# Eleven products on a constant tile at the head, the last product in two column halves, and orders laid anew, in a four-layer graph network kernel

## The edit

Five things: GpSimd fills a 128x512 float16 tile with ones first of all, and TensorE multiplies it by itself eleven times into a bank that nothing reads yet. The last row tile of the last sample is made after the first, in two column halves of 256 in two banks, each added and stored apart. TA goes before MR, and the five quarters made ahead are PF0 to PF2, PS0, PS1. VectorE starts with the statistics of sample a and does BR later. The rest of all orders is laid anew, and the counts of semaphores follow.

```diff
+WARM = (5, 6)
 ORDER = {
     "load": """
-        a0X W0A W0Q0 W1Q0 W0Q1 W1Q1 b0X W5LX0 W5LX1 W0M1 W1M1 W5LX2 W3M0 W3M1 W4M0 W4M1 W2M0 W2M1 W5M0 W5M1 W5LX3
+        a0X W0A W0Q0 W1Q0 W0Q1 W1Q1 b0X W0M1 W1M1 W3M0 W3M1 W5LX0 W2M0 W2M1 W4M0 W4M1 W5M0 W5M1 W5LX1 W5LX2 W5LX3
...
     "pe": """
-        W0MR W0TA W3PF0 W3PF2 W3PS0 W3PS2 a0QA a0AH0 a0AH1 W3PF1 W3PS1 a0QK W3PR0 W3PR1 W3PR2 W3PR3 a0AT0 a0AT1 a0AT2
-        a0AT3 W1MR W4PR0 W2MR a0OT W4PR1 W4PR2 W4PR3 b0AH0 b0QA a1T b0AH1 a1G0 b0QK a1G1 a1L0 a1L1 b0AT0 b0AT1 b0AT2
...
+        W0WU0 W0WU1 W0TA W0MR W3PF1 W3PF0 W3PF2 W3PS0 W3PS1 a0QA a0AH0 a0AH1 W3PR0 a0QK W3PR1 W3PS2 W3PR2 W3PR3 a0AT0
+        W1MR a0AT1 a0AT2 a0AT3 W4PR0 a0OT W2MR W4PR1 W4PR2 W4PR3 a1T b0QA b0AH0 b0AH1 a1G0 b0QK a1G1 a1L0 a1L1 a1GG
...
     "act": """
-        W0C W0BH0 W0BH1 a0H0 a0H1 W0AD W0EX a0N0 a0N1 a0QK a0AH0 a0AH1 b0N0 b0N1 b0H0 b0H1 a0UV W3CO0 a0EV0 a0EV1
...
+        W0C a0N0 a0H0 W0BH0 a0N1 W0AD a0H1 a0QK a0AH0 W0BH1 a0AH1 W3CO0 a0UV a0EV0 a0EV1 a0EH0 W3CO1 b0N0 W3CO2 a0EH1
...
     "dve": """
-        W0BR0 a0BS0 a0BS1 a0ST W0MF W0SC W0AD a0H0 a0H1 b0BS0 b0BS1 b0ST a0QM W5MX0 W0BR1 a0AH0 a0AH1 a0Q b0H0 W5MX1
-        W5MX2 b0H1 W2MX1 W2MX0 a0E0 a0E1 a0E2 a0E3 W1MX0 W1MX1 W1MF a0E4 W3MX0 W3MX1 a0RS W2MF W1SC a0OM0 a0OM1 W6MX0
...
+        a0BS0 a0BS1 a0ST W0MF W0SC a0H0 W0BR0 W0AD a0H1 a0QM b0BS0 b0BS1 b0ST a0AH0 a0AH1 W0BR1 a0Q W2MX1 W5MX0 W2MX0
+        a0E0 a0E1 W1MX1 W1MX0 W1MF a0E2 a0E3 a0E4 W1SC W3MX0 a0RS a0OM0 a0OM1 W3MX1 W5MX1 W2MF W1LO1 W2SC a0X0 W1FA
...
+        def ends_last(s, j, layer):
+            return (s, j, layer) == (1, PAIRS - 1, 3)
+        def y_columns(s, j, layer, nt):
+            if ends_last(s, j, layer) and nt == CT - 1:
+                return [slice(0, N // 2), slice(N // 2, N)]
+            return [slice(0, N)]
+        def y_bank(s, nt, columns):
+            return bank[s][nt + int(columns.start > 0)]
...
-                    pe.wait_ge(vl_done[s], vl_done.at(j, 2 * li + 1))
-                    product(1, 0, 0, start=True)
-                    product(1, 1, 0)
+                    if not ends:
+                        pe.wait_ge(vl_done[s], vl_done.at(j, 2 * li + 1))
+                        product(1, 0, 0, start=True)
+                        product(1, 1, 0)
                 else:
                     pe.wait_ge(vl_done[s], vl_done.at(j, 2 * li + 2))
-                    for nt in range(CT):
-                        product(nt, 0, 1, stop=True).then_inc(y_ps[s], 1)
+                    product(0, 0, 1, stop=True).then_inc(y_ps[s], 1)
+                    for columns in y_columns(s, j, layer, 1):
+                        if ends:
+                            product(1, 0, 0, start=True, columns=columns)
+                            product(1, 1, 0, columns=columns)
+                        product(1, 0, 1, stop=True, columns=columns).then_inc(y_ps[s], 1)
...
+            def warm_up(s, j, k, n):
+                if n == 0:
+                    pe.wait_ge(pool_made, 1)
+                for _ in range(WARM[n]):
+                    pe.matmul(bank[0][0][:], warm_tile[:, 0:P], warm_tile, start=True, stop=True)
...
+                    for n, columns in enumerate(y_columns(s, j, 3, ct)):
+                        act.wait_ge(x4_done[s], x4_done.at(j, ct + n + 1))
+                        act.dma_start(out_dram[2 * j + s][:, ct, columns], xs[s][:, ct, columns]).then_inc(x_stored[s], 16)
...
+                for n, columns in enumerate(y_columns(s, j, layer, nt)):
+                    dve.wait_ge(y_ps[s], y_ps.at(j, (0 if layer == 1 else 4) + nt + n + 1))
+                    dve.scalar_tensor_tensor(xs[s][:, nt, columns], y_bank(s, nt, columns)[:, columns], v_unscale[:, li:li + 1],
+                                             xs[s][:, nt, columns], ALU.mult, ALU.add).then_inc(done[s], 1)
...
+                pool.memset(warm_tile, 1.0).then_inc(pool_made, 1)
                 pool.memset(ident[:], 0.0).then_inc(pool_made, 1)
```

More of the change, by code:

```diff
@@ L45 @@
     "load": """
-        a0X W0A W0Q0 W1Q0 W0Q1 W1Q1 b0X W5LX0 W5LX1 W0M1 W1M1 W5LX2 W3M0 W3M1 W4M0 W4M1 W2M0 W2M1 W5M0 W5M1 W5LX3
-        W6LX0 W6LX1 W6LX2 W6LX3 A0X W4VO0 W4VO1 W4LX0 W4LX1 W4LX2 W4LX3 W3BC B0X W5LS0 W5LS1 W5LS2 W5LS3 W6LS0 W6LS1
+        a0X W0A W0Q0 W1Q0 W0Q1 W1Q1 b0X W0M1 W1M1 W3M0 W3M1 W5LX0 W2M0 W2M1 W4M0 W4M1 W5M0 W5M1 W5LX1 W5LX2 W5LX3
+        W6LX0 A0X W6LX1 W4VO0 W4VO1 W6LX2 W6LX3 W4LX0 W4LX1 W4LX2 W4LX3 W3BC B0X W5LS0 W5LS1 W5LS2 W5LS3 W6LS0 W6LS1
         W6LS2 W6LS3 W4LS0 W4LS1 W4LS2 W4LS3""",
@@ L49 @@
     "pe": """
-        W0MR W0TA W3PF0 W3PF2 W3PS0 W3PS2 a0QA a0AH0 a0AH1 W3PF1 W3PS1 a0QK W3PR0 W3PR1 W3PR2 W3PR3 a0AT0 a0AT1 a0AT2
-        a0AT3 W1MR W4PR0 W2MR a0OT W4PR1 W4PR2 W4PR3 b0AH0 b0QA a1T b0AH1 a1G0 b0QK a1G1 a1L0 a1L1 b0AT0 b0AT1 b0AT2
-        b0AT3 a1GG b0OT a1GL a1V0 a1TG a1V1 a1RL a1TL a1V2 a1V3 b1T a1KT b1G0 a1Y0 a1Y1 b1G1 b1L0 b1L1 b1GG b1GL a2S
-        b1RL b1TG b1TL b1V0 b1V1 b1V2 b1V3 b1KT A0AH0 A0QA b1Y0 b1Y1 A0AH1 B0QA a3T B0AH0 B0AH1 A0QK b2S a3G0 a3G1
-        a3L0 a3L1 B0QK a3GG b3T a3GL b3G0 b3G1 b3L0 b3L1 b3GG a3TG a3RL b3GL a3TL a3V0 a3V1 a3V2 a3V3 b3TL a3KT b3RL
@@ L55 @@
[L55 to L59, removed]
@@ L60 @@
-    "act": """
-        W0C W0BH0 W0BH1 a0H0 a0H1 W0AD W0EX a0N0 a0N1 a0QK a0AH0 a0AH1 b0N0 b0N1 b0H0 b0H1 a0UV W3CO0 a0EV0 a0EV1
[L62 to L73, removed]
@@ L74 @@
-    "dve": """
-        W0BR0 a0BS0 a0BS1 a0ST W0MF W0SC W0AD a0H0 a0H1 b0BS0 b0BS1 b0ST a0QM W5MX0 W0BR1 a0AH0 a0AH1 a0Q b0H0 W5MX1
-        W5MX2 b0H1 W2MX1 W2MX0 a0E0 a0E1 a0E2 a0E3 W1MX0 W1MX1 W1MF a0E4 W3MX0 W3MX1 a0RS W2MF W1SC a0OM0 a0OM1 W6MX0
[L77 to L90, removed]
@@ new lines @@
+        W0WU0 W0WU1 W0TA W0MR W3PF1 W3PF0 W3PF2 W3PS0 W3PS1 a0QA a0AH0 a0AH1 W3PR0 a0QK W3PR1 W3PS2 W3PR2 W3PR3 a0AT0
+        W1MR a0AT1 a0AT2 a0AT3 W4PR0 a0OT W2MR W4PR1 W4PR2 W4PR3 a1T b0QA b0AH0 b0AH1 a1G0 b0QK a1G1 a1L0 a1L1 a1GG
+        b0AT0 b0AT1 b0AT2 b0AT3 a1GL b0OT a1TL a1V0 a1RL a1TG a1V1 a1V2 a1V3 b1T b1G0 a1KT b1G1 a1Y0 a1Y1 b1L0 b1L1
+        b1GG A0QA b1GL a2S A0AH0 b1RL b1TL b1TG b1V0 b1V1 b1V2 b1V3 b1KT A0AH1 a3T b1Y0 A0QK B0QA b1Y1 B0AH0 B0AH1
+        a3G0 a3G1 B0QK b2S a3L0 a3L1 a3GG b3T a3GL b3G0 b3G1 b3L0 b3L1 b3GG a3RL a3TG b3GL a3TL a3V0 a3V1 b3TG a3V2
@@ new lines @@
+        a3V3 b3RL a3KT b3V0 b3TL b3V1 a3Y0 a3Y1 b3V2 b3V3 A0AT0 b3KT A0AT1 A0AT2 A0AT3 b3Y0 b3Y1 A0OT B0AT0 B0AT1
+        B0AT2 B0AT3 A1T B0OT A1G0 A1G1 A1L0 A1L1 A1GG A1GL A1V0 B1T A1TL A1RL A1TG A1V1 A1V2 A1V3 A1KT B1G0 A1Y0 A1Y1
+        B1G1 B1L0 B1L1 A2S B1GL B1GG B1V0 B1V1 B1RL B1TG B1TL A3T B1V2 B1V3 B1KT A3G0 B1Y0 B1Y1 A3G1 A3L0 A3L1 B2S
+        A3GL A3GG A3V0 A3V1 A3TL B3T A3RL A3TG B3G0 B3G1 B3L0 B3L1 A3KT B3GG B3GL A3V2 B3V0 B3TG B3TL B3RL B3V1 A3V3
+        B3V2 B3V3 B3KT A3Y0 A3Y1 B3Y0 B3Y1""",
@@ new lines @@
+    "act": """
+        W0C a0N0 a0H0 W0BH0 a0N1 W0AD a0H1 a0QK a0AH0 W0BH1 a0AH1 W3CO0 a0UV a0EV0 a0EV1 a0EH0 W3CO1 b0N0 W3CO2 a0EH1
+        a0EV2 a0EV3 W3CO3 W0EX a0EH2 a0EH3 W1HI1 W2HI1 a0OM0 a0OM1 W1HI0 W2HI0 a0AT0 a0AT1 b0H0 W4CO0 W3HI1 b0H1 b0N1
+        a1N0 W4CO1 W4CO2 a1N1 W4CO3 a1T0 b0QK a1T1 b0AH0 b0AH1 W3HI0 a1G0 b0UV a1G1 b0EV0 b0EV1 b0EH0 b0EV2 b0EV3
+        b0EH1 b0EH2 b0EH3 W0SH a1L0 a1L1 b0OM0 b0OM1 a1CG a1CL b0AT0 b0AT1 a1EG b1N0 b1N1 a1V0 b1T0 b1T1 a1V1 a1KL
+        a1KT A0N0 A0N1 b1G0 b1G1 B0N0 A0H0 A0H1 W5HI0 B0N1 B0H0 W5HI1 a2N0 b1L0 b1L1 a2H0 a2H1 A0QK a2N1 W5HI2 W5HI3
+        b1CL b1CG B0H1 b1EG W6HI1 A0AH0 b1KL W6HI0 a3N0 a3N1 b1V0 b1KT b1V1 A0AH1 a3T0 W6HI2 a3T1 W6HI3 B0QK A0UV
+        W4HI0 B0AH0 B0AH1 A0EV0 b2H0 b2N0 b2H1 b2N1 a3G0 a3G1 A0EH0 W4HI1 B0UV b3N0 a3L0 a3L1 b3N1 b3T0 B0EV0 b3T1
+        W4HI2 A0EV1 W4HI3 A0EH1 b3G0 b3G1 a3CG a3CL b3L0 A0EV2 A0EV3 b3L1 B0EV1 b3CL A0EH2 b3CG a3EG a3KL a3V0 a3V1
+        B0EH0 a3KT b3EG b3KL a3ST B0EV2 B0EV3 B0EH1 b3V0 b3V1 A0EH3 B0EH2 B0EH3 b3KT A0OM0 A0OM1 A0AT0 A0AT1 A1N0 A1N1
+        B0OM0 B0OM1 A1T0 A1T1 b3ST B0AT0 B0AT1 A1G0 A1G1 A1L0 A1L1 B1N0 B1N1 A1CG A1CL A1EG A1KL B1T0 B1T1 A1KT A1V0
+        A1V1 A2H0 B1G0 B1G1 A2H1 A2N0 B1L0 A2N1 B1L1 B1CL B1CG A3N0 A3N1 B1EG B1KL A3T0 A3T1 B1KT B1V0 B1V1 A3G0 B2H0
+        B2N0 B2N1 B2H1 A3G1 A3L0 A3L1 A3CL A3CG B3N0 B3N1 B3T0 B3T1 A3KL A3EG B3G0 B3G1 B3L0 A3V0 B3L1 B3CL B3CG A3KT
+        B3EG B3V0 A3V1 B3KL B3KT B3V1 A3ST B3ST""",
@@ new lines @@
+    "dve": """
+        a0BS0 a0BS1 a0ST W0MF W0SC a0H0 W0BR0 W0AD a0H1 a0QM b0BS0 b0BS1 b0ST a0AH0 a0AH1 W0BR1 a0Q W2MX1 W5MX0 W2MX0
+        a0E0 a0E1 W1MX1 W1MX0 W1MF a0E2 a0E3 a0E4 W1SC W3MX0 a0RS a0OM0 a0OM1 W3MX1 W5MX1 W2MF W1LO1 W2SC a0X0 W1FA
+        a0X1 a1BS0 a1BS1 a1ST b0H0 b0H1 W5MX3 W1LO0 W3LO1 W5MX2 W2LO0 W2LO1 a1T0 b0QM a1T1 W6MX0 b0AH0 b0AH1 W3LO0 b0Q
+        W6MX1 W6MX2 A0BS0 A0BS1 a1G0 a1G1 b0E0 W6MX3 W4MX0 b0E1 b0E2 b0E3 W4MX1 a1DG b0E4 A0ST a1L0 a1L1 b0RS b0OM0
+        b0OM1 W4MX3 W4MX2 W3MF a1DL b0X0 b0X1 b1BS0 b1BS1 b1ST a1RW a1RL a1BG a1V0 b1T0 b1T1 B0BS0 a1K a1V1 B0BS1 a1KT
```

(56 more changed lines are left out.)

## What the kernel has to compute

```python
def layernorm(x): m, v = x.mean(-1), x.var(-1); return (x - m) / sqrt(v + 1e-5)

# x: (32, 256, 512) float32, adj: (256, 256) symmetric, about 3% filled
h = relu(layernorm(x)); x = x + L0(h, adj)   # q, k rows; att = softmax(leaky(q + k)); relu(adj @ (h @ att.T) + bm)
h = relu(layernorm(x)); x = x + L1(h, adj)
h = relu(layernorm(x)); x = x + L2(h)        # (adj * adj).T @ h + bias
h = relu(layernorm(x)); x = x + L3(h, adj)   # as L1, with weights of its own

def L1(h, mask):
    z_l, z_g, v = h @ W_lang.T, h @ W_grav.T, h @ W_V.T
    zn = z_l / norm(z_l)
    A_l = relu(zn @ zn.T) * not_eye
    A_g = exp(-dist2(z_g, z_g) / (2 * sigma**2)) * not_eye
    K = w * row_normal(A_l * mask) + (1 - w) * row_normal(A_g * mask)
    return (K @ v) @ W_O.T
```

## Where the time went without the edit

| | |
|---|---|
| time, median of 3 | 296.37 us (295.8 to 296.81) |
| the profiled execution's own time | 295.27 us |
| its span on core 0 / spans of all cores | 293.5 us / 288.1 to 293.5 us |
| TensorE busy, core 0 | 275.3 us (94%) |
| VectorE, ScalarE busy | 226.1 us, 163.7 us |
| TensorE busy from 48 to 284 us | 233.63 of 236.00 us |
| DMA share 9.9 to 11.7 / 13.7 to 15.5 us | 0.98 / 1.02 |
| granted clock, 36 to 40 us / 40 to 44 us, core 0 | 0.65 / 0.93 (core 6: 1.00 / 1.00) |
| TensorE's wait for E_a, core 0 / 6 / 5 | 2.0 / 2.1 / 1.4 us |
| first load of x: issued, landed after | 0.79 us, 5.6 us |
| the stores of b, 256 KB each, to landing | 2.1 us |

### Its profile

One profiled execution on the slowest core, in us unless ns is written; L12 is line 12 of the kernel. 1 busy time (PEld: TensorE's weight loads), 2 busy tenths in 40 slices (PEclk: granted clock), 3 DMA queues, 4 the chain that ended last, 5 costly groups with the idle time before them and its releaser, 6 DMA issues.

```text
span 293.5 us, 5387 instructions; the slowest of 8 cores (288.1 to 293.5 us)
## 1 busy us (share of the span) xinstructions
PE 275.3 (94%) x2073; PEld 200.3 (68%) x2077; DVE 226.1 (77%) x630; ACT 163.7 (56%) x290; POOL 32.7 (11%) x58
## 2 busy tenths in 40 slices
PE   0699799999999999999999999999999989999995
PEld 0364554798867956879996577887778458778752
DVE  0878898799999999889869998653767873967475
ACT  2647629669673957777776633634516445163440
POOL 2110002613021111101100000110001011020000
PEclk9999979999999999999999999999999999999999
DMA  5949811722042221112000012000000000000003
GB/s 123 315 155 306 277 45 73 251 76 71 3 99 71 74 71 38 43 69 46 29 0 2 0 73 74 0 2 0 2 0 2 1 0 2 2 1 0 2 0 143
DMA packets 10271, 18.64 MB, mean 64 GB/s; under 512 B 1155, under 2 KB 1539, under 8 KB 10246
## 3 DMA queue, kind: packets, MB, share of 16 engines
q1 hardware_dynamic: 8944, 16.19, 17.8%
q10 hardware_dynamic: 1302, 2.11, 2.0%
HBM read 15.15 MB, written 3.15 MB: 62 GB/s over the span
## 4 chain that ended last, share of the span: by engine, by line
PE 76%; DVE 5%; ACT 3%; POOL 1%; issue 1%; DVEq 0%
PE bank_a L673 14%; PE bank_b L673 14%; PE bank_b L758 7%; PE bank_a L758 6%; PE bank_b L559 5%; PE bank_b L840 5%; PE bank_a L559 5%; PE bank_a L697 1%; PE bank_a L700 1%; PE bank_a L647 1%; PE bank_a L729 1%; PE bank_a L623 1%; PE bank_b L697 1%; PE bank_b L647 1%; PE bank_b L700 1%; PE bank_b L729 1%
## 5 line engine op out<-in xcount | busy, mean ns | idle before, releaser
L673 PE MATMUL bank_b<-hT_b,w_grav_h 128*128 128x256 f16 x128 | 21.9, 273 | 0.0
L673 PE MATMUL bank_a<-hT_a,w_grav_h 128*128 128x256 f16 x128 | 21.8, 273 | 0.1
L673 PE MATMUL bank_b<-hT_b,w_lang_h 128*128 128x256 f16 x128 | 21.6, 273 | 0.0
L673 PE MATMUL bank_a<-hT_a,w_lang_h 128*128 128x256 f16 x128 | 21.6, 273 | 0.0
L758 PE MATMUL bank_a<-w_vo_h,hT_a 128*128 128x512 f16 x64 | 20.3, 379 | 0.0
L758 PE MATMUL bank_b<-w_vo_h,hT_b 128*128 128x512 f16 x64 | 20.2, 379 | 0.0
L1439 POOL TENSOR_TENSOR rstd_a<-var_in_a,minus_half 128x2 f32<-128x2 f32 x8 | 7.0, 878 | 99.2 <-DVE var_in_a L1105 99.2
L973 ACT ACTIVATE zz_a<-bank_a 128x512 f16<-128x512 f32 x16 | 9.4, 591 | 15.6 <-PE bank_a L673 15.6
L973 ACT ACTIVATE zz_b<-bank_b 128x512 f16<-128x512 f32 x16 | 9.4, 589 | 12.5 <-PE bank_b L673 12.5
L1188 DVE SCALAR_TENSOR_TENSOR zz_b<-bank_b,zz_b 128x512 f16<-128x512 f32 x16 | 11.0, 686 | 6.5 <-ACT zz_b L973 6.3
L840 PE MATMUL bank_b<-E_b 128*128 128x512 f32 x32 | 15.3, 633 | 0.0
...
## 6 DMA issues: line engine op xcount, KB each, us to landing
...
```

Of the source, the lines that this page charges most:

```text
L673: mm = pe.matmul(to, w[a][:, dt, et * P:(et + 1) * P], hT[s][part][:, dt, :], start=part == 0 and b == 0 and e == 0 and n == 0, stop=part ...
```

## Expected

The prediction took TensorE to bound the kernel, with gains only at the head, in its few gaps and behind its last product. 0.7 + 1.7 + 0.6 + 0.3 = 3.3 us gave 293.1 us, range 290.3 to 295.8 us.

## Measured

Change in run time: +0.67%.

The changed kernel took 298.4 us (median of 20 runs, 295.87 to 299.5) against 296.36 us before: ratio 1.0067, 95% interval 1.0046 to 1.0087. It is slower by 0.7%; forecast were 293.1 us. Runs slowed by a disturbed die are left out of the ratios and mean spans, though not of the medians. The profiled execution took 295.87 us, the shortest of the 20, so its waits are those of a good run: its eight spans average 291.3 us, as those of the kernel before do in its profile, while the mean of the changed kernel's runs is 293.5 us. A good part of the loss is therefore not in this profile.

The account below looks back on a forecast made before the run.

Parts of the forecast that it names:

- the new orders: In the middle of the kernel, new orders can win at most 2.4 us, TensorE's idle time there; counted at 0.3 us.
- products on ones: At the head, eleven products keep TensorE busy so the first float32 products no longer run slow; 0.7 us gain.
- column halves: At the end, the last add is 0.35 us shorter and the last store carries half; 0.6 us gain together.
- unless: At the head, the gap between the products on ones and adj's landing might let the slow start return; no size given.
- the slow start: At the head, the first eight float32 products run slow after TensorE stood idle for ten microseconds; put at 0.9 us.
- The wait for E_a and sample a's earlier start: Sample a starts up to 1 us earlier; TensorE's 1.98 us wait and core 0's low clock mostly go; 1.7 us together.
- The strongest way to the other side: Between 16 and 60 us, TensorE waits behind a late load or VectorE step; 4 us more than saved, 297.5 us.

## Afterwards

### Why the prediction was wrong

**The main cause: the new orders, which the prediction counted as a gain of 0.3 us.** With all orders of before put back, and the products on ones and the column halves kept, the kernel took 296.13 us, 0.9973 times the kernel before (interval 0.9935 to 1.0011), where the changed kernel took 1.0067 times (1.0046 to 1.0087): the orders cost 0.94%, some 2.8 us. The failed step was to bound what orders can do in the middle by TensorE's idle time there (2.4 us between 48 and 284 us). That bounds a gain, not a loss. VectorE was the second full engine: on core 6 of the kernel before it was busy for 32.00 of the 34 us from 50 to 84 us. The new order puts two of its steps ahead of steps that TensorE waits for, although their loads land late: between 55 and 65 us the maximum of grav's third quarter (VectorE waits 1.8 to 3.3 us for loads of this matrix, on all eight cores), and between 83 and 90 us the first statistics of sample B (up to 4.6 us, on five of the cores). In the kernel before neither wait exists. The load of grav's third quarter is late because it is issued only when VectorE is done with the quarter whose buffer it takes. On core 5 that is 3.5 us before VectorE comes for it, where it was 9.2 us before, and it lands after 5.9 us. TensorE's idle time, mean of the cores, rose from 0.19 to 3.62 us between 50 and 84 us and from 0.15 to 1.44 us between 84 and 115 us.

**How much of it is which wait.** With the maximum of grav's third quarter moved behind a projection and two statistics (and one maximum of another matrix by one step), the kernel took 296.49 us, 1.9 us less; its ratio of 1.0011 (0.9982 to 1.0041) lies clear of the changed kernel's. By the ratios that is some 1.7 of the 2.8 us. The profiles agree in the place, with idle time between 50 and 84 us down from 3.62 to 2.15 us, but not in the size: 0.8 us of it came back between 84 and 115 us. That this wait costs because VectorE has little slack to make it up fits these numbers and was not tested apart. Moving the work on sample B alone left 298.6 us: its wait went, and new ones came between 96 and 115 us. What a perfect repair would give stays open; with both moved the kernel still took 296.62 us.

**What stays open.** The changed kernel's profile is that of its shortest run, and its eight spans average 291.3 us, no more than before. The mean of all its runs is 293.5 us, and on 34 of their 152 core spans the mean granted clock is 0.983 or less, on none in the profiled one. With the old orders back and the products kept it is 6 of 56. In profiles of the kernels with the new orders the clock also falls behind waits of TensorE between 70 and 110 us, on core 6 of the changed kernel to 0.65 from 92 to 96 us. So a low clock behind the new waits is probably part of the loss; how much was not measured.

**The products on ones, forecast at 0.7 us of gain, gave none alone.** Added alone to the kernel before, the ratio was 1.0008 (0.9968 to 1.0048). They run at the low pace themselves (631 ns median on core 0), end at 5.3 to 6.2 us and are followed by idle time. In the changed kernel that lasts until adj lands. On the four cores where it was 0.24 to 0.71 us, the next ten float32 products took 4.56 us. On the four where it was 2.65 to 3.44 us, the granted clock fell to 0.50 (1.2 GHz) and they took 5.76 to 6.71 us, about as long as without any products on ones (5.84 to 7.27 us). The prediction named this gap as an "unless" and gave it no price and no share of the cores; the clock fell on half of them in the changed kernel's profile and on seven of eight with the products alone, where the idle time is 2.3 to 4.7 us. This agrees with the Trainium skill, page "TensorE: Matmul & The Clock Gate", section "HAM oscillation — how this bites in real kernels": a short burst of products followed by a wait on a DMA lets the clock drop, and the next burst starts slow. With 19 products instead of 11 no core of the profile had a low clock between 8 and 16 us, and the kernel took 297.05 us against 298.4 us; the intervals of the two just overlap. The forecast also took the price of the slow start, 0.9 us, from core 0, where the first eight float32 products took 4.46 us; on the eight cores of the kernel before they took 4.39 to 5.90 us.

**They did matter on top of the new orders.** There the turning of adj comes first, so the idle time behind them is shorter. The first projection of layer 1 starts at 52.7 us with them and at 54.0 us without (mean of the cores), where added alone to the kernel before they leave it at 56.0 against 55.9 us. Without them the changed kernel took 301.5 us (four runs), a loss larger than these 1.3 us. TensorE's idle time between 84 and 115 us was then 4.55 us against 1.44 us and the mean granted clock there 0.93 against 0.99, and VectorE waited 2.3 to 5.7 us for the load of sample B on every core. How the shift at the head brings this about was not followed.

**The wait for E_a and sample a's earlier start, forecast at 1.7 us, came true.** TensorE's idle time from 14 to 50 us went from 1.23 us to zero, and core 0's granted clock, 0.65 from 36 to 40 us before, reads 1.00 there. The first projection of layer 1, which has the same steps ahead of it in both orders but for the products on ones, starts at 52.7 us instead of 55.9 us: 1.9 us of the 3.2 us are there without the products. These 3.2 us at the head were larger than the 2.4 us forecast for it. They are gone 30 us later: the first projection of sample b starts at 85.2 against 84.4 us, though one step fewer lies ahead of it.

**The column halves, forecast at 0.6 us, gave 0.75 us:** from the end of the last product to the end of the span 3.61 us became 2.86 us, and with the old orders 2.85 us. The mechanism was right.

**The strongest way to the other side was right in kind:** a new order that waits behind a late load or VectorE step, to 297.5 us. It was placed at 16 to 60 us; the waits lie at 55 to 112 us. All outcomes on the slow side together were given a chance of 7%, for a change that laid the whole order of all engines anew.
